# Every second group of the second sorted part: the packed columns are multiplied by VectorE and not by GpSimd

## The diff under test

In groups 13, 15, ..., 31 (ten of the twenty of the second part) the multiply of the mask by `EPC` is issued by VectorE, right behind its weight multiply, and GpSimd leaves it out. A new semaphore counts these; whoever needs the columns of a group waits for the counter of the engine that made them. Operands, shapes and results are the same.

```diff
@@ -314,6 +314,7 @@
         lh_ready = sem("lh_ready")
         as_ready = sem("as_ready")
         ap_ready = sem("ap_ready")
+        vp_ready = sem("vp_ready")
         oi_ready = [sem(f"oi_ready{s}") for s in range(4)]
         grp_done = sem("grp_done")
         gs_ready = [sem(f"gs_ready{j}") for j in range(2)]
@@ -489,6 +490,16 @@
 
             return G // 2 + 1 if G < GA else GA // 2 + G - GA + 1
 
+        def by_vector(G):
+
+            return G >= GA and (G - GA) % 2 == 1
+
+        def columns_made(eng, G):
+            if by_vector(G):
+                eng.wait_ge(vp_ready, (G - GA) // 2 + 1)
+            else:
+                eng.wait_ge(ap_ready, G + 1 if G < GA else GA + (G - GA) // 2 + 1)
+
         def moved(G):
 
             return 2 * (G // 4) + G % 2 + 1
@@ -712,7 +723,7 @@
                 for c in range(issued, so_far):
                     gather(c)
                 issued = so_far
-                if n + 1 < LATER:
+                if n + 1 < LATER and not by_vector(GA + n + 1):
                     group_columns(GA + n + 1)
             for c in range(issued, COLS_A):
                 gather(c)
@@ -1186,7 +1197,7 @@
             def local_columns(G):
                 of = before(G)
                 if of >= 0:
-                    dve.wait_ge(ap_ready, of + 1)
+                    columns_made(dve, of)
                     if of % 2 == 0 or of >= GA:
                         dve.wait_ge(as_ready, weighed(of))
                 V.tensor_tensor(buffer_of(LHA, LHB, G), per_row(LC), per_chunk(LCOL, G, LC), ALU.is_equal).then_inc(lh_ready, 1)
@@ -1209,6 +1220,11 @@
             def columns_of(G, j, lo, hi, earlier):
                 dve.wait_ge(placed[j], earlier)
                 V.tensor_scalar(OJ[:, j, lo:hi], iota_c[:, lo:hi], JPAIR[:, G // 2:G // 2 + 1], None, ALU.is_equal).then_inc(oj_ready[j], 1)
+
+            def edge_columns(G):
+                dve.wait_ge(lh_ready, G + 1)
+                dve.wait_ge(grp_done, before(G) + 1)
+                V.tensor_tensor(buffer_of(ASA, ASB, G)[:, :, LC:2 * LC], buffer_of(LHA, LHB, G), per_chunk(EPC, G, LC), ALU.mult).then_inc(vp_ready, 1)
 
             def pair_columns(G):
 
@@ -1320,6 +1336,8 @@
                 if G + 1 < NG:
                     local_columns(G + 1)
                     edge_weights(G + 1)
+                    if by_vector(G + 1):
+                        edge_columns(G + 1)
                 if G % 2:
                     pair_columns(G - 1)
                 elif n < GA:
@@ -1755,7 +1773,7 @@
                 of, s = before(G), turn(G)
                 if G % 2 == 0 or G >= GA:
                     pe.wait_ge(as_ready, weighed(G))
-                pe.wait_ge(ap_ready, G + 1)
+                columns_made(pe, G)
                 pe.wait_ge(oi_ready[G % 4], G // 4 + 1)
                 if of >= 0:
                     pe.wait_ge(gs_ready[of // 2 % 2], moved(of))
```

## The computation

```python
xn = _layernorm(x, axis=-1)
...
msgs = edge_val[:, None] * X[edge_col]
h = jax.ops.segment_sum(msgs, edge_row, num_segments=N_NODES)
return h @ W.T + b
```

## Baseline

| what | value |
|---|---|
| median of 3 runs | 907.37 us (907.16 to 910.0) |
| profiled execution, its own time | 908.63 us |
| span in its profile | 906.9 us |
| busy over the span: TensorE, VectorE, ScalarE, GpSimd | 84%, 76%, 46%, 64% |
| busy in 170 to 180 us: TensorE, VectorE, ScalarE, GpSimd | 8.35, 9.93, 9.84, 8.17 us |
| busy in 280 to 290 us: TensorE, VectorE, ScalarE, GpSimd | 8.94, 7.42, 9.28, 8.30 us |
| idle time of GpSimd between its gathers, 140 to 306 us | 110 times, 0.3 us each, 31.2 us |
| GpSimd's multiplies of all 32 groups | 1.58 to 1.60 us each |
| GpSimd's waits for VectorE's mask, 140 to 306 us | 1, 0.6 us |

### Profiler output for the unedited kernel

The page is one execution under the profiler, slowest core; times in us unless marked ns, Lnnn a source line. Parts: engine busy times, 40 slices in busy tenths (PEclk is TensorE's granted clock), DMA queues, the critical chain, the costliest instruction groups (busy, mean ns, idle before and its releaser), DMA issues.

```text
span 906.9 us, 14011 instructions
## 1 busy us (share of the span) xinstructions
PE 759.3 (84%) x4337; PEld 621.9 (69%) x4337; DVE 685.7 (76%) x1952; ACT 417.2 (46%) x1010; POOL 579.7 (64%) x648
## 2 busy tenths in 40 slices
PE   6598958888878878898886988888786688999997
PEld 5467947767767556665655766666664438999996
DVE  8979966999888665555646698898886667666786
ACT  2466772947659024333332324334333147566551
POOL 3845768888788777777777577777777100533452
PEclk9799988999998999999999899999999888999999
DMA  8021022323232433434343244343436501000000
GB/s 255 35 71 42 1 79 85 93 82 93 82 93 82 122 103 105 129 102 128 104 128 104 79 126 128 106 129 106 128 106 113 42 0 59 19 18 25 24 31 32
DMA packets 38994, 76.87 MB, mean 85 GB/s; under 512 B 9812, under 2 KB 22537, under 8 KB 38921
## 3 DMA queue, kind: packets, MB, share of 16 engines
q0 software_dynamic: 21120, 57.70, 23.9%
q1 hardware_dynamic: 17800, 18.29, 6.4%
HBM read 69.48 MB, written 6.48 MB: 84 GB/s over the span
## 4 chain that ended last, share of the span: by engine, by line
PE 39%; DVE 20%; issue 7%; ACT 2%; DVEq 1%; POOLq 0%; POOL 0%; ACTq 0%
PE bank L2013 15%; DVE X L1289 9%; PE bank L1806 8%; PE bank L1856 5%; DVE ARENA L1277 3%; PE bank L1863 2%; PE bank L1642 2%; PE bank L1871 2%; PE bank L1982 1%; PE bank L1764 1%; PE bank L1919 1%; DVE TX L1382 1%; DVE KS L1337 1%; DVE TX L1387 1%; DVE ST L1388 1%
## 5 line engine op out<-in xcount | busy, mean ns | idle before, releaser
L699 POOL DMA_INDIRECT ARENA<-xg_rows,ARENA x440 | 421.5, 958 | 140.3 <-issue 126.4
L1289 DVE TENSOR_TENSOR X<-bank,X 128x256 f32 x440 | 185.1, 421 | 135.1 <-PE bank L1806 116.3
L1806 PE MATMUL bank<-ARENA 128*128 128x256 f32 x880 | 227.3, 397 | 50.3 <-DVE X L1289 37.7
L1806 PEld LDWEIGHTS bank<-ARENA 128*128 128x128 f32 x880 | 164.1, 196 | 94.2 <-DVE X L1289 51.0
L1277 DVE TENSOR_SCALAR ARENA<-iota,ARENA 128x128 f32<-128x128 f32 x440 | 158.1, 364 | 0.0
L1764 PE MATMUL bank<-OIA,ASA 128*128 128x128 f32 x676 | 92.2, 301 | 13.1 <-issue 6.0
L1764 PEld LDWEIGHTS bank<-OIA,ASA 128*128 128x128 f32 x676 | 90.6, 217 | 16.7 <-issue 14.3
L816 ACT ACTIVATE OIA<-iota,LANE 128x128 f32<-128x128 f32 x286 | 85.9, 389 | 6.0 <-PE bank L1764 5.6
L986 ACT ACTIVATE HF<-bank,FB 128x262 f32<-128x262 f32 (+1 forms) x96 | 47.0, 489 | 43.5 <-PE bank L2013 22.2
L726 POOL TENSOR_TENSOR XN<-XN,B2C 128x256 f32<-128x256 f32 x25 | 18.8, 753 | 63.2 <-DVE B2C L1572 63.2
L2013 PE MATMUL bank<-QH,W1L 128*128 128x262 f32 (+1 forms) x192 | 56.4, 294 | 1.7 <-DVE W1L L1541 1.7
(11 more groups left out here) (313 smaller groups left out, 1538.0 us busy)
## 6 DMA issues: line engine op xcount, KB each, us to landing
ARENA<-xg_rows,ARENA POOLq DMA_INDIRECT x440, 2.8
FW1A<-in_exp_w SPq DMA_DIRECT2D x8, 512.0 KB, 4.0
xg_rows<-XGS SPq DMA_DIRECT2D x12, 256.0 KB, 2.1
out<-YO SPq DMA_DIRECT2D x24, 128.0 KB, 1.7
X<-in_x SPq DMA_DIRECT2D x1, 1664.0 KB, 13.2
X<-in_x SPq DMA_DIRECT2D x1, 1536.0 KB, 8.9
FW<-in_exp_w SPq DMA_DIRECT2D x2, 512.0 KB, 4.4
QKVW<-in_qkv_wT SPq DMA_DIRECT2D x1, 768.0 KB
```

The lines of the kernel that those rows point to most:

```text
L699: pool.indirect_dma_start(RING[:, at, :], None, xg_dram, bass.IndirectOffsetOnAxis(ap=SIX[:, c:c + 1], axis=0)).then_inc(gathered[at // HA ...
L1289: V.tensor_tensor(xt, pair_bank(pair)[:, half * C:(half + 1) * C], xt, ALU.add).then_inc(x_added, 1)
L1806: ins = T.matmul(pair_bank(pair)[:, u * C:(u + 1) * C], SEL[:, t % 2 * HAND + k, :], RING[:, h * HAND + k, :], start=True, stop=True)
```

## On the chip

Change in run time: -1.0%.

The changed kernel takes 899.8 us (median of 10 runs, 894.37 to 902.14) against 908.49 us (median of 10 runs, 906.08 to 910.93) for the kernel before, run beside it. The ratio is 0.9898, with a 95% interval of 0.9876 to 0.992. The profiled execution of the changed kernel took 896.58 us and has a span of 894.9 us, so the trace shows an execution 3 us faster than the median. The forecast of 898.5 us, 893 to 904, held.

What follows compares the result with a forecast made beforehand. GpSimd and VectorE bound the interleaved stage, VectorE held to GpSimd's pace. From 9 us over twelve steps, 0 to 3 us over the last eight, and 1 us subtracted for the handover, it predicted 898.5 us, range 893 to 904.

Steps and rivals of the forecast that it cites:

- The comparison beside GpSimd's multiply: VectorE's comparison making OJ, second sorted part: 2.34 us while GpSimd multiplies, 0.38 us otherwise, so VectorE follows GpSimd's pace.
- Ten operations of 1.02 us: The multiplies VectorE gains in the interleaved stage, about 1.02 us each, expected to leave room below GpSimd's 33 us.
- the first twelve steps: Start of the interleaved sorting and gathering: GpSimd should still set the pace, and 12 x 0.75 = 9 us go.
- The last eight steps: End of the interleaved stage: fewer OJ comparisons, TensorE's products hold the loop part of the time; gain 0 to 3 us.
- the handover to the second table: Passage from the interleaved steps to the second table, for which the prediction subtracts 1 us.
- What follows: Everything behind the interleaved stage, which should only start earlier; no size given.
- The way to slower: VectorE is the bound, stalls stay whole, each added multiply counts: 10 x 1.02 us less little, near 912 us; slower 0.05.

## Looking back

### Why the prediction was right

The main cause is the one forecast: in the second sorted part GpSimd's own sequence, six gathers and a multiply of 1.59 us every 9.01 us, set the pace, and the change takes ten of these multiplies away. With one idle gather (1.25 us) put back on GpSimd in each of the ten steps, and the multiplies left on VectorE, the kernel went from a ratio of 0.9898 to 1.0068 of the kernel before. With VectorE's stalls taken away and GpSimd left alone, the ratio was 1.001. GpSimd's sequence, from the first of its 132 gathers in this part to the last, took 194.3 us before and 182.3 after the change, 194.2 with the idle gather put back and 193.6 with the stalls gone. The forecast was 898.5 us; 899.8 us was measured.

- "The comparison beside GpSimd's multiply takes 2.34 us and 0.38 us without; VectorE is held to GpSimd's pace." Right, and shown: the stalls were a symptom. Without them VectorE waited 30.7 us for TensorE in place of 18.7, and TensorE waited for GpSimd's multiply.
- "Ten operations of 1.02 us fit on VectorE." Right. They took 1.02 us each. With a multiply also left on GpSimd in each of the ten steps they took 24.0 us in all, and the stretch between the two tables still grew by only 1.5 us.
- "GpSimd still sets the pace over the first twelve steps, 12 x 0.75 = 9 us." The mechanism held, the size came out lower: from the mask of group 12 to that of group 24 the profiled executions took 122.4 us before and 115.0 after, 7.4 us less. Two of GpSimd's steps took 16.6 us where it waited for nothing (16.4 forecast). It waited 2.3 us in all for VectorE's masks, so VectorE was close behind: four steps took 33.0 to 34.8 us from group 18 to 30, where the forecast had 33 for GpSimd and 31.3 for VectorE. With every multiply moved these twelve steps took 102.9 us, with every second one 102.0; there VectorE had six multiplies more, and gathers that met VectorE's multiplies took 9.0 us longer over the whole part, a price that the forecast lacks (1.1 us in the changed kernel). The steps of groups 14 to 18 did become shorter still, by 5.9 us.
- "The last eight steps give 0 to 3 us." Too low in the trace: from group 24 to 30 the changed kernel gained 1.9 us (52.5 to 50.6), and from there to the second table another 4.1.
- "Subtract 1 us for the handover to the second table." Whether it is taken from the time or from the gain isn't said; only the second reading, with 1.5 us for the last eight steps, gives a gain of 9.5 us, near the 10.0 that the forecast stands for. The 4.1 us of the two traces would be the place for it. But with only the last group's multiply moved the timed ratio was 0.999 (0.9972 to 1.0007), so a large gain there isn't confirmed.
- "What follows should only start earlier." Not quite. In the profiled execution the stretch is 13.4 us shorter and the span 12.0 us. The first attention step took 14.66 us at a granted clock of 0.88, where it took 12.63 at 1.00 before. The medians differ by only 8.7 us; where the other executions lose the rest no trace shows. The cause of the lower clock stays open.
- "The way to slower ends near 912 us." Its own term, 10 x 1.02 us and little less, leads from 908 to about 918 us. It did not come to that.

So the mechanism was right and its size roughly so, but that 899.8 lies so near 898.5 is in part luck: in the traces the stretch gained 13.4 us, more than the ten forecast, and the medians kept 8.7 of it.

### What to carry to other kernels

An engine that waits for nothing and is busy only eight tenths of the time can be the bound: read the spacing of its operations, issue gaps included, and ask which neighbour keeps exactly that spacing. An operation that stretches to the end of another engine's is a sign of being held, not proof that the stretch costs time; put back the time alone and take away the stall alone before either is called the cause, and count all stalls of the engine, since they move: with the idle gather put back, OJ was mostly free of them and the selections were not. Once the load is moved, look where the old bound still holds: here a burst of gathers at the start still delayed one multiply by 6.6 us, and moving all nineteen brought a ratio of 0.9834. Equal times of two kernels in one stretch don't show that an engine is no longer the bound; look at what it did there.

### What the runs showed of the hardware

The stall of VectorE beside GpSimd's multiply hangs on where the operands lie. A comparison of tensor and scalar, all in SBUF, took 2.34 us in place of 0.38, and as an operation on two SBUF tensors 2.38 us. With one of the two operands in PSUM it took 0.47 us in the one place where it met a multiply, and the selections that read PSUM took 0.40 to 0.41 us in all 47 places where they did. The Trainium skill, page "SBUF — State Buffer", section "Who interferes with whom", states that VectorE and GpSimd share a port pair, which an operation in a two-port mode needs, and that an operation with two SBUF inputs contends with a GpSimd instruction that reads SBUF, one with at most one SBUF input and outside the two-port modes not. These numbers agree. The new multiply on VectorE also has two SBUF inputs: in the changed kernel it took 1.02 us in all ten places, none of them beside a multiply of GpSimd, and with a multiply left on GpSimd it took 2.63 to 3.06 us in the seven places where the two met.

It works the other way too. With every multiply moved to VectorE, the gather that GpSimd began while VectorE's multiply ran ended 0.81 to 0.82 us after the end of that multiply in 18 of 19 places, and was up to 1.77 us long in place of 0.95.

The freedom has a small price: the selection takes 0.40 us from PSUM and 0.34 us from SBUF.
